# Sorted second mixture: routing in four pieces, ranks as f16 products, three groups of row slots

## The chip, the cores and the metric

The kernel runs on one core of one Trainium2 chip. The metric is the device time of one execution in microseconds (us); three executions before the change took 1872.12, 1875.68 and 1880.20 us, median 1875.68.

## What is computed

Two layers on x of 8 x 1024 tokens with 128 features. Each layer is a graph attention and a mixture of experts, both added to x. The change is in the last part, the second mixture, whose reference is, cut to what matters:

```
def _L1_ffn_ref(x, W1, b1, Wg, bg, Wd, bd):     # x: layernorm of the residual, 8192 tokens
    H = gelu(xf @ W1 + b1)                      # 128 -> 512
    probs = softmax(H @ Wg + bg)                # 8 experts
    assign = argmax(probs)
    out = 0
    for e in range(8):
        y = H @ Wd[e] + bd[e]                   # 512 -> 128
        out = out + where(assign == e, probs[:, e] * y, 0)
    return out
```

Only one expert of eight counts for a token.

## The kernel before

`experts1` computes the second mixture; everything ahead of it (prepare, two attentions, the first mixture) is the same in both kernels apart from one renamed semaphore in `prepare`. In its part of the trace it takes the last 370 us of the span.

It works in two passes over the tokens that overlap in time. **First pass**: 16 units of 4 tiles (a tile is 128 tokens). For a unit m TensorE (PE) turns the normalised tiles (`turn`), multiplies them with W1 in four parts (`hidden(m, j)`, three f16 products for one f32 product), ScalarE (ACT) takes the gelu of each part, VectorE (DVE) makes its low half (`h_low`), and PE makes the logits (`logits(m)`, 48 small matmuls). For each batch g of two units DVE finds the expert (`gate`, eight steps, ending in the one-hot `hot` and its sum `hot_sum`), and PE counts with triangular and all-ones matrices how many tokens of the same expert come earlier (`rank(g)`: 8 matmuls, and 3 more for the second batch of a segment). Four units are a **segment** of 16 tiles; there are four segments, 0 to 3.

When a segment is ranked, DVE runs `route(s)` (11 steps: where each expert's rows begin, which expert owns each sorted tile, the probabilities) and `places(g)` for its two batches (4 steps each: the row number of each token). GpSimd (POOL) then scatters the 16 tiles into `sorted_x` in DRAM, ordered by expert (`scatter`, one indirect DMA per tile).

**Second pass**: 23 sorted tiles per segment, 92 in all, each of one expert. SyncE (SP) loads rows of four tiles at a time into `xb` (a group; two groups of slots) and for each tile the expert's matrix into `wb` (320 KB, six slots; `value_load` reads the expert from the table). At a **step** n PE turns tile n+2 (`turn_tile`, L2014), multiplies tile n with W1 (`hidden_tile`, L2022, 12 f16 matmuls) and tile n-1 with its expert's matrix (`output_tile`, L2032, 4 f32 matmuls). ACT casts the turned tile and takes the gelu; DVE makes the turned tile's low half (`tile_low`, L2272), for which the turn of the next tile waits, and adds the bias (`bias_tile`, L2278). POOL gathers the results back in token order (`gather`), and DVE adds them to x (`add`).

The order is written out by hand: each engine's code runs over quarters, quarter = 4m + j, 104 of them. In a quarter come first the sorted steps of that quarter (one or two, 23 in 16 quarters, from quarter 33 on), then part j of unit m (up to quarter 63), then logits, turn or rank. On DVE the steps' `tile_low` and `bias_tile` come first, then `h_low`, `gate`, `x_low`, then `route` and `places`, then adds. `route(s)` and its `places` stand in one quarter, j = 0 of m = 4s + 5: quarters 20, 36, 52 and 68. The first tile of segment s is turned at quarters 33, 49, 65 and 81. Engines run their queues in order; a wait holds up everything behind it on that engine.

Lines of the trace: L1966 `turn`, L1976 `hidden`, L1991 `logits`, L2000 and L2002 the 8 rank matmuls, L2005 and L2007 its 3 others, L2189 `x_low`, L2194 `h_low`, L2225 the last step of `gate`, L2234 to L2254 `route`, L2262 to L2268 `places`, L1925 scatter, L1936 gather, L1901 the load of rows, L1905 the load of an expert's matrix.

## Time and profile before

| | us |
|---|---|
| three executions | 1872.12, 1875.68, 1880.20 |
| profiled execution | 1884.61, of which span 1882.8 |
| second mixture in the span | from about 1513 to the end |
| PE, first to last matmul of the sorted tiles | 1601 to 1851.5 |
| PE busy, whole span | 1528.4 (81%) |
| DVE busy | 1337.9 (71%) |
| ACT busy | 818.1 (43%) |

Times in the rows below count from the start of the span. A row of a timeline gives start, duration, engine, line, operation, and in brackets how long the engine had been idle before it and what ended that. Durations of PE overlap, since matmuls are pipelined: how long a stretch lasts is read from the starts. A tile of 128 f32 columns on PE is shown as two instructions for one matmul.

### The profile page before, as it was taken

To read this page: it belongs to the slowest core of one execution; us is meant where nothing else is said; L and a number is where in the kernel's file an instruction comes from. 1 tells how busy PE (TensorE), PEld (TensorE's weight loads), DVE (VectorE), ACT (ScalarE), POOL (GpSimd) and SP (SyncE) were. 2 spreads that over 40 slices of the span, in tenths; PEclk is the share of its full clock that TensorE was granted. 3 is DMA by queue.
4 is the path that set the end of the run, shared out by engine and by line. 5 is a ranking of instruction groups with operands and counts; after the bars stand their busy time and mean duration, and the time that the engine had idled before them with its cause. 6 is when DMAs were issued, how large, how long until landed. Compare 5 with 4: busy or idle time off the path is not lost. (4 is left out here: it accounts for less than half of the span.)

```text
span 1882.8 us, 37286 instructions
## 1 busy us (share of the span) xinstructions
PE 1528.4 (81%) x14130; PEld 804.8 (43%) x14202; DVE 1337.9 (71%) x2672; ACT 818.1 (43%) x1275; POOL 463.3 (25%) x469
## 2 busy tenths in 40 slices
PE   5769999999999399999999566788777547899882
PEld 3522222222222156666666451222222124688882
DVE  6636777777777678888887578999998556544432
ACT  2466666666666154444444260001000057565441
POOL 2340000000000125555555410200002114306434
PEclk9889999999999799999999778989999867899996
DMA  8543433333333550000000171222320120446684
GB/s 279 223 160 85 118 108 109 108 108 108 108 108 75 182 201 2 1 2 2 1 2 2 74 268 42 82 81 96 114 101 13 32 65 31 155 156 193 224 281 137
DMA packets 130165, 199.36 MB, mean 106 GB/s; under 512 B 35824, under 2 KB 83760, under 8 KB 128464
## 3 DMA queue, kind: packets, MB, share of 16 engines
q1 hardware_dynamic: 106928, 179.02, 28.9%
q10 hardware_dynamic: 18976, 9.70, 1.8%
q0 software_dynamic: 4096, 8.40, 1.5%
q8 instruction: 109, 1.79, 0.4%
q14 instruction: 56, 0.46, 0.1%
HBM read 109.50 MB, written 57.41 MB: 89 GB/s over the span
## 5 line engine op out<-in xcount | busy, mean ns | idle before, releaser
L655 ACT ACTIVATE arena<-ps 128x1024 f32<-128x1024 f32 x256 | 248.2, 1022 | 189.8 <-PE ps L582 189.8
L1242 DVE SCALAR_TENSOR_TENSOR arena<-arena,masks 128x1024 f32<-128x1024 f32 x256 | 316.6, 1307 | 8.8 <-PEq L1194 5.3
L1211 PE MATMUL ps<-arena 128*32 128x512 f32 x2048 | 247.4, 629 | 72.6 <-DVE arena L1242 72.6
L674 DVE TENSOR_SCALAR arena<-arena 128x1024 f32<-128x1024 f32 x256 | 170.1, 676 | 91.8 <-ACT arena L655 90.3
L1496 ACT ACTIVATE arena<-ps 128x512 f16<-128x512 f32 x256 | 152.1, 595 | 172.1 <-PE ps L1426 170.4
L1462 PEld LDWEIGHTS ps<-arena 128*128 128x128 f16 x3072 | 191.1, 98 | 60.1 <-DVE arena L1601 5.0
L1426 PE MATMUL ps<-arena 128*128 128x512 f16 x768 | 208.4, 382 | 6.4 <-DVE arena L1601 6.2
L1462 PE MATMUL ps<-arena 128*128 128x128 f16 x3072 | 210.9, 219 | 1.4 <-DVE arena L1601 0.7
L1601 DVE SCALAR_TENSOR_TENSOR arena<-ps,arena 128x512 f16<-128x512 f32 x256 | 172.4, 685 | 55.4 <-ACT arena L1496 54.6
L1714 POOL TENSOR_TENSOR arena<-arena 128x512 f32<-128x512 f32 (+2 forms) x192 | 157.1, 818 | 158.9 <-DVE arena L1660 148.2
L1211 PEld LDWEIGHTS ps<-arena 128*32 128x32 f32 x2048 | 62.9, 115 | 250.7 <-issue 130.2
L603 PE MATMUL ps<-arena 128*32 128x512 f32 x1024 | 126.1, 611 | 20.8 <-DVE arena L691 19.8
L790 POOL TENSOR_TENSOR arena<-arena,minus_half 128x8 f32<-128x8 f32 x8 | 15.4, 1925 | 511.4 <-DVE arena L70 511.4
L575 PE MATMUL ps<-masks,ident 128*128 128x512 bf16 x449 | 119.5, 381 | 19.9 <-ACT arena L655 10.5
L594 PE MATMUL ps<-arena,ones 128*32 128x512 f32 x1024 | 123.1, 598 | 1.2 <-DVE arena L674 1.2
L1184 POOL TENSOR_TENSOR arena<-arena 128x1024 f32<-128x1024 f32 x8 | 42.9, 5362 | 324.7 <-DMA arena<-gat_rec 324.7
L691 DVE TENSOR_TENSOR arena<-ps,arena 128x1024 f32<-128x1024 f32 x64 | 78.2, 1222 | 42.3 <-DMA arena<-rec_rows 42.2
L2032 PE MATMUL ps<-arena 128*128 128x128 f32 x736 | 107.2, 290 | 0.5 <-DVE arena L2278 0.5
L582 PE MATMUL ps<-arena 32*128 32x512 f16 x1536 | 105.8, 378 | 0.0
L575 PEld LDWEIGHTS ps<-masks,ident 128*128 128x128 bf16 x512 | 39.2, 97 | 147.4 <-ACT arena L655 103.5
L2032 PEld LDWEIGHTS ps<-arena 128*128 128x128 f32 x736 | 94.0, 200 | 0.7 <-issue 0.6
L1288 ACT ACTIVATE arena<-arena 128x1024 f32<-128x1024 f32 x8 | 8.5, 1057 | 193.8 <-POOL arena L1184 193.8
(227 smaller groups left out, 2251.7 us busy)
## 6 DMA issues: line engine op xcount, KB each, us to landing
arena<-rec_rows SPq DMA_DIRECT2D x256, 128.0 KB, 2.7
arena<-arena SPq DMA_DIRECT2D x92, 320.0 KB, 3.0
arena<-gat_rows SPq DMA_DIRECT2D x8, 2048.0 KB, 7.4
qk_parts<-arena SPq DMA_DIRECT2D x8, 1024.0 KB, 4.4
arena<-qk_parts SPq DMA_DIRECT2D x32, 256.0 KB, 2.8
gat_values<-arena SPq DMA_DIRECT2D x16, 512.0 KB, 2.9
arena<-gat_values SPq DMA_DIRECT2D x16, 512.0 KB, 8.5
sorted_x<-arena SPq DMA_DIRECT2D x12, 512.0 KB
```

Of the source, the lines that this page charges most:

```text
L575: nc.tensor.matmul(k.ps[:, BANKS[h], :], k.ident16[:], halves(k.masks[:, c, :])[half], start=True, stop=False)
L603: last = nc.tensor.matmul(k.ps[h * HS:(h + 1) * HS, CTX_BANK + half, :], buffers.v[u][:, c * P + h * HS:c * P + (h + 1) * HS], pm[:, c % S ...
L655: nc.scalar.activation(weights(c, n), k.bank2(BANKS[2 * (n % 2)]), ACT.Exp, scale=SCALE).then_inc(exp_done, 1)
L674: nc.vector.tensor_scalar(p, p, E_LO, E_HI, ALU.max, ALU.min).then_inc(clip_done, 1)
L1211: last = nc.tensor.matmul(k.ps[h * HS:(h + 1) * HS, 4 * u + bank + half, :], w[:, u, c * P + h * HS:c * P + (h + 1) * HS], halves(pm[:, 4 ...
L1242: nc.vector.scalar_tensor_tensor(out=pm[:, 4 * (c % 2) + h, :], in0=rows[:, u, h, :], scalar=small[:, u, c * H + h:c * H + h + 1], in1=edg ...
L1426: last = nc.tensor.matmul(k.ps[:, H_BANKS[c % 3], :], w1[:, wp, j * P:(j + 1) * P], xT[:, m % 4, xp, :], start=(n == 0), stop=(n == 2))
L1462: last = nc.tensor.matmul(k.bank2(bank)[:, (j // 2) * D:(j // 2 + 1) * D], h[:, n % 2, hp, j, i * P:(i + 1) * P], w2[:, wp, j, :], start=( ...
L1496: nc.scalar.activation(h[:, m % 2, 0, j, :], k.ps[:, H_BANKS[c % 3], :], ACT.Relu).then_inc(hi_done, 1)
L1601: stt(out=h[:, m % 2, 1, j, :], in0=k.ps[:, H_BANKS[c % 3], :], scalar=0.0, in1=h[:, m % 2, 0, j, :], op0=ALU.max, op1=ALU.subtract).then_ ...
L1714: tt(y[:, 0:width], y[:, 0:width], y[:, width:2 * width], ALU.add).then_inc(sum_step, 1)
L2032: last = nc.tensor.matmul(k.ps[:, Y_BANK, 0:D], hb[:, n % 2, j * P:(j + 1) * P], wb[:, n % SLOTS, j * D:(j + 1) * D], start=(j == 0), stop ...
```

## The change

DVE's `route` becomes a generator that yields four times. For segment 0 all four pieces still run in quarter 20; for segments 1 to 3 one piece runs in each of four quarters (36 to 39, 52 to 55, 68 to 71). `places` of both batches is the last piece. `logits` of the first unit of segments 1 to 3, which waits for the places of the segment before, moves from quarters 21, 37 and 53 to 24, 40 and 56. `hot` and the two matrices of `rank` become f16 (`ranks16`, a copy that ACT makes once); the 3 matmuls on `hot_sum` stay f32. `xb` has three groups of slots, and SP issues the rows of the next group ahead of the matrices of this one, except over the border of a segment. In `prepare` the semaphore `masks_made` is folded into `start_ready`, which frees one.

```diff
-    hot = a.take([2, G, E])
+    hot = a.take([2, G, E], F16)
+    ranks16 = a.take([2 * P], F16)
-    xb = a.take([2 * XGROUP, D])
+    xb = a.take([XSLOTS * XGROUP, D])
...
-            for s in range(SEGS):
-                sp.wait_ge(table_step, TABLE_STEPS * (s + 1))
-                sp.wait_ge(scattered[s % 2], 16 * SEG_TILES * (s // 2 + 1))
-                for r in range(SORTED):
-                    n = SORTED * s + r
-                    if r % XGROUP == 0:
-                        q = group(n)
-                        if q >= 2:
-                            s0, q0 = divmod(q - 2, XGROUPS)
-                            sp.wait_ge(tile_turned, SORTED * s0 + min(SORTED, XGROUP * (q0 + 1)))
...
+            def load_rows(q):
+                s, of_s = divmod(q, XGROUPS)
+                if of_s == 0:
+                    sp.wait_ge(scattered[s % 2], 16 * SEG_TILES * (s // 2 + 1))
+                if q >= XSLOTS:
+                    s0, q0 = divmod(q - XSLOTS, XGROUPS)
+                    sp.wait_ge(tile_turned, SORTED * s0 + min(SORTED, XGROUP * (q0 + 1)))
...
+            for n in range(TILES):
+                s, r = divmod(n, SORTED)
+                if r == 0:
+                    sp.wait_ge(table_step, TABLE_STEPS * (s + 1))
+                    load_rows(group(n))
+                if r % XGROUP == 0 and r // XGROUP + 1 < XGROUPS:
+                    load_rows(group(n) + 1)
...
             def rank(g):
                 pe.wait_ge(gate_step, GATE_STEPS * (g + 1))
+                pe.wait_ge(w_high, 3)
...
-                nc.tensor.matmul(ranks, before, flat, start=True, stop=False, skip_group_check=True)
+                nc.tensor.matmul(ranks, before16, flat, start=True, stop=False, skip_group_check=True)
                 for back_by in range(1, G):
-                    last = nc.tensor.matmul(ranks[:, back_by * E:G * E], ones, flat[:, 0:(G - back_by) * E],
+                    last = nc.tensor.matmul(ranks[:, back_by * E:G * E], ones16, flat[:, 0:(G - back_by) * E],
...
-                if j == 1 and 1 <= m <= UNITS:
+                if j == 1 and 1 <= m <= UNITS and (m - 1) % SEG_UNITS:
                     logits(m - 1)
+                if quarter == 5 or j == 0 and m >= 6 and (m - 2) % SEG_UNITS == 0 and m - 2 < UNITS:
+                    logits(m - 1 if quarter == 5 else m - 2)
...
+            nc.scalar.copy(ranks16, ex.ranks).then_inc(w_high, 1)
...
                 t.did(red(ends, below, AX.X, ALU.add))
+                yield
...
                 t.did(red(owner, passed, AX.X, ALU.add))
+                yield
...
                 assert t.n == TABLE_STEPS
+                yield
+                for g in range(SEG_BATCHES * s, SEG_BATCHES * (s + 1)):
+                    places(g)
+                yield
...
-                if j == 0 and m % SEG_UNITS == 1 and 1 <= m // SEG_UNITS <= SEGS:
-                    s = m // SEG_UNITS - 1
-                    route(s)
-                    for g in range(SEG_BATCHES * s, SEG_BATCHES * (s + 1)):
-                        places(g)
+                if m % SEG_UNITS == 1 and 1 <= m // SEG_UNITS <= SEGS:
+                    if j == 0:
+                        pieces = route(m // SEG_UNITS - 1)
+                    for _ in range(1 if m // SEG_UNITS > 1 else 4):
+                        next(pieces, None)
```

DVE at quarter 52, where segment 2 is routed, before (L2278 `bias_tile`, L2194 `h_low`, the rest `route`):

```order
L2278 TENSOR_TENSOR arena<-ps,arena 128x128 [waits m1_yb_stored0,m1_y_made]
L2194 TENSOR_TENSOR arena<-arena 128x512 [waits m1_gelu_done]
L2234 TENSOR_TENSOR arena<-ps,arena 128x128 [waits m1_place_step,m1_table_step,m1_ranked]
L2237 TENSOR_REDUCE arena<-arena 128x8 [waits m1_table_step]
L2239 TENSOR_TENSOR arena<-arena 128x64 [waits m1_table_step]
L2241 TENSOR_REDUCE arena<-arena 128x8 [waits m1_table_step]
L2243 TENSOR_TENSOR arena<-arena 128x8 [waits m1_table_step]
L2244 TENSOR_TENSOR arena<-arena 128x184
L2247 TENSOR_SCALAR arena<-arena 128x8 [waits m1_table_step]
L2248 TENSOR_REDUCE arena<-arena 128x23
```

and in the changed kernel, from the same place (L2296 is `bias_tile`, L2206 `h_low`, L2290 `tile_low`, L2246 to L2256 `route`):

```order
L2296 TENSOR_TENSOR arena<-ps,arena 128x128 [waits m1_yb_stored0,m1_y_made]
L2206 TENSOR_TENSOR arena<-arena 128x512 [waits m1_gelu_done]
L2246 TENSOR_TENSOR arena<-ps,arena 128x128 [waits m1_place_step,m1_table_step,m1_ranked]
L2249 TENSOR_REDUCE arena<-arena 128x8 [waits m1_table_step]
L2251 TENSOR_TENSOR arena<-arena 128x64 [waits m1_table_step]
L2253 TENSOR_REDUCE arena<-arena 128x8 [waits m1_table_step]
L2290 TENSOR_TENSOR arena<-ps,arena 128x128 [waits m1_thi_done]
L2296 TENSOR_TENSOR arena<-ps,arena 128x128 [waits m1_yb_stored0,m1_y_made]
L2290 TENSOR_TENSOR arena<-ps,arena 128x128 [waits m1_thi_done]
L2296 TENSOR_TENSOR arena<-ps,arena 128x128 [waits m1_yb_stored0,m1_y_made]
L2206 TENSOR_TENSOR arena<-arena 128x512 [waits m1_gelu_done]
L2256 TENSOR_TENSOR arena<-arena 128x8 [waits m1_table_step]
```

Two steps' `tile_low` and `bias_tile` now stand between the first four steps of `route` and the next.

PE at the first logits of segment 2 (unit 8), before, in quarter 37, ahead of the turn of the next sorted tile (L2014):

```order
L1976 MATMUL ps<-arena 128x512 [waits m1_gelu_done]
L1976 MATMUL ps<-arena 128x512 x2
L1991 MATMUL ps<-arena 128x8 [waits m1_place_step,m1_gate_step,m1_hlo_done]
L1991 MATMUL ps<-arena 128x8 x47
L2014 MATMUL ps<-ident_sb,arena 128x128 [waits m1_tlo_done,m1_xb_loaded1]
```

and in the changed kernel, in quarter 40 (L1984 `hidden(10, 0)`, L1999 `logits(8)`, L2023 `turn_tile`):

```order
L1984 MATMUL ps<-arena 128x512 [waits m1_gelu_done,m1_xlo_done]
L1984 MATMUL ps<-arena 128x512 x2
L1999 MATMUL ps<-arena 128x8 [waits m1_place_step,m1_gate_step,m1_hlo_done]
L1999 MATMUL ps<-arena 128x8 x47
L2023 MATMUL ps<-ident_sb,arena 128x128 [waits m1_tlo_done,m1_xb_loaded2]
```

The wait for the places is the same and stands three quarters later, as do the places.

SP at the border into a segment with `scattered1`, before:

```order
L1905 DMA arena<-arena 128x640
L1901 DMA arena<-sorted_x 128x4x128 [waits m1_tile_turned,m1_scattered1,m1_table_step]
L1902 TENSOR_LOAD route_table
L1902 ISA x2
L1905 ISA [waits m1_y_done]
```

and in the changed kernel:

```order
L1913 DMA arena<-arena 128x640
L1901 DMA arena<-sorted_x 128x4x128 [waits m1_tile_turned,m1_scattered1,m1_table_step]
L1901 DMA arena<-sorted_x 128x4x128 [waits m1_tile_turned]
L1910 TENSOR_LOAD route_table
L1910 ISA x2
```

The rows of two groups are now issued there; the first of them stands where it stood, behind the last matrix of the segment before and the wait for all 16 scatters.

## Rows read from the trace of the kernel before

**Rows 1.** Whom PE waited for, from 1513 us on: total, times, longest.

```profile
PE ps L2014 <- DVE arena L2272: 19.6, 7, 5.0
PE ps L2014 <- DMA arena<-sorted_x: 8.9, 5, 3.2
PE ps L2000 <- DVE arena L2225: 8.5, 4, 2.8
PE ps L1991 <- DVE place_i L2268: 2.4, 1, 2.4
```

**Rows 2.** Timeline of PE: two turns in a row of the last stretch (tiles 68, 69).

```profile
1796.25 0.27 PE L2014 MATMUL ps<-ident_sb,arena 128*128 128x128 f32 x1
...
1797.98 0.27 PE L2014 MATMUL ps<-ident_sb,arena 128*128 128x128 f32 x1
```

**Rows 3.** Timeline of PE: quarters 36 to 40, then 52 to 56.

```profile
1617.79 0.82 PE L1976 MATMUL ps<-arena 128*128 128x512 f16 x3
...
1625.31 0.45 PE L2014 MATMUL ps<-ident_sb,arena 128*128 128x128 f32 x1 [4.97 <-DVE arena L2272]
...
1642.03 0.82 PE L1976 MATMUL ps<-arena 128*128 128x512 f16 x3 [0.29 <-DVE arena L2189]
...
1691.36 0.81 PE L1976 MATMUL ps<-arena 128*128 128x512 f16 x3
...
1713.60 0.82 PE L1976 MATMUL ps<-arena 128*128 128x512 f16 x3 [0.29 <-DVE arena L2189]
```

**Rows 4.** Timeline of DVE: routing of segment 1, first row of each later piece.

```profile
1620.16 0.28 DVE L2234 TENSOR_TENSOR arena<-ps,arena 128x128 f32<-128x128 f32 x1
...
1621.31 0.17 DVE L2243 TENSOR_TENSOR arena<-arena 128x8 f32<-128x8 f32 x1
...
1622.22 0.17 DVE L2250 TENSOR_SCALAR route_table<-arena 1x23 int32<-1x23 f32 x1
...
1622.90 0.23 DVE L2262 TENSOR_TENSOR arena<-ps,arena 128x64 f32<-128x64 f32 x1
...
1624.80 0.34 DVE L2272 TENSOR_TENSOR arena<-ps,arena 128x128 f16<-128x128 f32 x1
```

**Rows 5.** Timeline of PE: rank 5, then the logits of unit 12.

```profile
1687.22 0.33 PE L2000 MATMUL ps<-arena 128*128 128x64 f32 x2
...
1688.92 0.41 PE L2005 MATMUL ps<-arena 128*128 128x64 f32 x2
...
1703.23 1.34 PE L1991 MATMUL ps<-arena 128*128 128x8 f16 x48
```

**Rows 6.** Groups by line, from 1370 us on: busy, mean ns, idle before.

```profile
L2059 ACT ACTIVATE arena<-arena 128x512 f16<-128x512 f32 x1 | 0.6, 630 | 12.8 <-DVE arena L2154 12.8
```

**Rows 7.** Timeline of POOL: last scatter of segment 0, first and last of segment 3.

```profile
1594.89 0.96 POOL L1925 DMA_INDIRECT sorted_x<-arena,place_i  x1 [0.31 <-issue]
...
1762.52 1.00 POOL L1925 DMA_INDIRECT sorted_x<-arena,place_i  x1 [23.37 <-DVE place_i L2268]
...
1781.62 0.95 POOL L1925 DMA_INDIRECT sorted_x<-arena,place_i  x1 [0.30 <-issue]
```

**Rows 8.** Timeline of SP: first loads of rows of segments 0 and 3.

```profile
1597.21 0.39 SPq L1901 DMA_DIRECT2D arena<-sorted_x  x1
...
1793.29 0.53 SPq L1901 DMA_DIRECT2D arena<-sorted_x  x1
```

**Rows 9.** Timeline of PE: a wait in the last stretch, and its last output.

```profile
1815.26 0.33 PE L2014 MATMUL ps<-ident_sb,arena 128*128 128x128 f32 x1 [3.24 <-DMA arena<-sorted_x]
...
1818.38 0.42 PE L2014 MATMUL ps<-ident_sb,arena 128*128 128x128 f32 x1
...
1850.41 1.13 PE L2032 MATMUL ps<-arena 128*128 128x128 f32 x8 [0.47 <-DVE arena L2278]
```

**Rows 10.** Windows: PE, PEld, DVE, ACT, POOL busy (instructions), PE clock, DMA share, GB/s.

```profile
1783.00:1793.00 10.00, 8.24 (x97) 8.01 (x96) 3.29 (x13) 4.06 (x9) 7.50 (x8) 1.00 1.02 331
...
1833.00:1843.00 10.00, 8.14 (x97) 7.92 (x95) 2.96 (x11) 4.06 (x9) 6.27 (x7) 1.00 0.94 304
```

More of the change, by code:

```diff
@@ L184, in prepare @@
             "weights_loaded", "consts_ready", "bias_made", "start_ready", "sign_ready", "flags_turned",
-            "masks_made", "edge_made", "stat_step", "xn_done", "pow_done", "turned", "xnT_done",
+            "edge_made", "stat_step", "xn_done", "pow_done", "turned", "xnT_done",
             "proj_done", "high_done", "low_done", "v_copied", "xb_done")]
@@ L1771, in experts1 @@
     PASSES = ((0, 0), (0, 1), (1, 0))
-    SLOTS, XGROUP, XN = 6, 4, 6
+    SLOTS, XGROUP, XSLOTS, XN = 6, 4, 3, 6
     SEG_UNITS, SEG_BATCHES = SEG_TILES // T, SEG_TILES // G
@@ L1812, in consts @@
         return ex.route[:, at_[0] - n:at_[0]]
-    before, ones = ex.ranks[:, 0:P], ex.ranks[:, P:2 * P]
+    ones = ex.ranks[:, P:2 * P]
+    before16, ones16 = ranks16[:, 0:P], ranks16[:, P:2 * P]
     key, whole = consts(E), consts(SEG_TILES)
@@ L1825, in experts1 @@
     scattered = [sem(f"scattered{i}") for i in range(2)]
-    xb_loaded = [sem(f"xb_loaded{i}") for i in range(2)]
+    xb_loaded = [sem(f"xb_loaded{i}") for i in range(XSLOTS)]
     wb_loaded = [sem(f"wb_loaded{i}") for i in range(SLOTS)]
@@ L1889, in _ @@
         def _(sp):
-            for s in range(SEGS):
-                sp.wait_ge(table_step, TABLE_STEPS * (s + 1))
-                sp.wait_ge(scattered[s % 2], 16 * SEG_TILES * (s // 2 + 1))
-                for r in range(SORTED):
-                    n = SORTED * s + r
-                    if r % XGROUP == 0:
-                        q = group(n)
-                        if q >= 2:
-                            s0, q0 = divmod(q - 2, XGROUPS)
-                            sp.wait_ge(tile_turned, SORTED * s0 + min(SORTED, XGROUP * (q0 + 1)))
-                        rows, tiles_in = sorted_rows(scr.sorted_x, s, r // XGROUP)
-                        sp.dma_start(xb[:, slot_of(n):slot_of(n) + tiles_in, :], rows).then_inc(xb_loaded[q % 2], 16)
-                    expert = sp.value_load(table[0:1, s, r:r + 1], min_val=0, max_val=E - 1)
-                    if n >= SLOTS:
-                        sp.wait_ge(y_done, n - SLOTS + 1)
-                    sp.dma_start(wb[:, n % SLOTS, :], ex.wd[:, bass.ds(expert, 1), :].rearrange("p o c -> p (o c)")
-                                 ).then_inc(wb_loaded[n % SLOTS], 16)
+            def load_rows(q):
[5 more added lines that the diff above has]
+                    sp.wait_ge(tile_turned, SORTED * s0 + min(SORTED, XGROUP * (q0 + 1)))
+                rows, tiles_in = sorted_rows(scr.sorted_x, s, of_s)
+                slot = q % XSLOTS * XGROUP
+                sp.dma_start(xb[:, slot:slot + tiles_in, :], rows).then_inc(xb_loaded[q % XSLOTS], 16)
@@ new lines, in _ @@
+            for n in range(TILES):
[5 more added lines that the diff above has]
+                    load_rows(group(n) + 1)
+                expert = sp.value_load(table[0:1, s, r:r + 1], min_val=0, max_val=E - 1)
+                if n >= SLOTS:
+                    sp.wait_ge(y_done, n - SLOTS + 1)
+                sp.dma_start(wb[:, n % SLOTS, :], ex.wd[:, bass.ds(expert, 1), :].rearrange("p o c -> p (o c)")
+                             ).then_inc(wb_loaded[n % SLOTS], 16)
@@ L1984, in logits @@
                     pe.wait_ge(gate_step, GATE_STEPS * (g - 1) + 1)
-                if m and m % SEG_UNITS == 0:
+                if m % SEG_UNITS == 0 and m:
                     pe.wait_ge(place_step, PLACE_STEPS * g)
@@ L2010, in turn_tile @@
             def turn_tile(n):
-                pe.wait_ge(xb_loaded[group(n) % 2], 16 * (group(n) // 2 + 1))
+                pe.wait_ge(xb_loaded[group(n) % XSLOTS], 16 * (group(n) // XSLOTS + 1))
                 if n:
                     pe.wait_ge(tlo_done, n)
-                nc.tensor.transpose(k.ps[:, T_BANK, 0:P], xb[:, slot_of(n), :], k.ident[:]).then_inc(tile_turned, 1)
+                nc.tensor.transpose(k.ps[:, T_BANK, 0:P], xb[:, group(n) % XSLOTS * XGROUP + n % SORTED % XGROUP, :], k.ident[:]).then_inc(tile_turned, 1)
             def hidden_tile(n):
```

6 lines of the change are left out of this document (3 added, 3 removed).

## The prediction

> **What bounds the kernel now.** Only the second mixture changes, so I read only the span from 1513 us on. First the list of whom PE waited for there [rows 1]: seven waits of a turned tile for DVE's `tile_low` (19.6 us), five for rows from DRAM (8.9), four of a rank for the gate (8.5), one of the logits for the places (2.4). Then PE's timeline: in the last stretch, where only sorted tiles are left, the turns follow each other every 1.73 us and PE has no gap [rows 2]; a step is 1.735 us and PE sets the pace. The first pass alone (to 1601) is a ring of PE, ACT and DVE in which none is full. The end is 16 gathers behind the last output and adds behind them, the same in both kernels, so what counts is when the last output ends: 1850.41 + 1.13 = 1851.54 [rows 9].
>
> Three of the seven waits for `tile_low` are long, one in each of quarters 37, 53 and 69: 4.97, 4.97 and 4.04. The reader sees why on DVE [rows 4]: between 1620.16 and 1624.80 it does route and places, 4.64 us without a break, and the next `tile_low` stands behind them; PE turns 0.51 us after that `tile_low` began [rows 3]. After such a wait PE goes on at half clock: after 3.24 us of idling the next turn came 3.12 us later, not 1.735 [rows 9].
>
> **The change part by part.** Savings are in the time of the profiled execution (span 1882.8 in 1884.61).
>
> *Routing of segment 1.* The pieces last 1.15, 0.91, 0.68 and 1.90 us [rows 4]. DVE still comes to the first at 1620.16, since `h_low` ahead of it waits for ACT. So the turn can come at 1621.31 + 0.51 = 1621.8, 3.5 earlier, after a wait of 1.4, and I expect no fall of the clock after it. From there to the end of quarter 40 are 5 steps (8.7), 4 hidden parts (2.6; the row's 0.82 overlaps the next by some 0.17 [rows 3]), a turn of four tiles (0.4, estimated from 0.27 for one, overlapping [rows 2]), and the logits of unit 8 (1.34 with overlap, 1.2 without [rows 5], moved here from quarter 37): 12.9. New waits: pieces 2 and 3 fit behind PE's work up to 0.4; the last piece stands behind `h_low` and `x_low`, the logits in quarter 40 wait for it, and behind the logits on PE stand the next turn and ACT's gelu of unit 10: with `x_low` ahead 1.8. That gives 1636.9 against 1642.03 + 0.65 before [rows 3]: **5.7 saved**. A bound from the rows: nothing if each piece stalls PE by its length and the clock still falls, 8 if no piece is seen.
>
> *Routing of segment 2.* Before, from the hidden part of quarter 52 to that of quarter 56, 1713.60 - 1691.36 + 0.65 = 22.9, against 24.9 in segment 1 [rows 3]; after, 19.2 as there. **3.7 saved** (0 to 6).
>
> *Ranks.* The 8 f32 matmuls last 1688.92 - 1687.22 = 1.70 [rows 5]. No row has an f16 matmul of this width beside changing weights; the nearest are the logits, 48 in 1.34 with 8 columns (0.028 each): 8 of them 0.22; at twice that 0.45. I take 0.35, so 1.35 less for each of 8 ranks. Ranks 3 to 7 stand where PE is the bound, but the turn behind a rank waits for a `tile_low` that DVE does after the gate, so part of it is seen again: I take 5.4 of 6.8. **5.4 saved** (0 to 6.8). The f16 one-hot costs DVE the same number of instructions on the same elements; I take 0.
>
> *First pass.* The wait of the logits for places (2.4) goes [rows 1], but the logits of unit 4 now stand between `hidden(6, 0)` and the gelu that waits for them: 1.3 back [rows 5]. Ranks 0 to 2 save 1.35 each, but `hidden` after them waits for `x_low`: 0.5 each. ACT's copy of 128x256 to f16 stands ahead of the first normalise: under the 0.63 of 128x512 [rows 6], I take 0.4. **2.1 saved** (loss of 1 to gain of 5).
>
> *Last stretch.* Two things help: the third wait for `tile_low` (4.04) is spread, and the five waits for rows (8.9) go, since none of them is at the first group of a segment and each later group is issued four steps, 6.9 us, earlier, where the longest wait is 3.24 [rows 9]. One thing hurts: the places of segment 3 come last of four pieces. Before, the first scatter began at 1762.52 [rows 7], so the lump, whose first places end 3.7 after its start (2.74 and half of 1.90 [rows 4]), began near 1758.6. Now quarters 69 to 71 with five steps (8.7) stand between, with waits of 0.8 and 0.5 where the pieces hold up `tile_low`: the first scatter begins near 1769.5. Behind it are 16 scatters, 1781.62 + 0.95 - 1762.52 = 20.05; from the end of the last to SP's load 1597.21 - 1595.85 = 1.36; from load to turn 1797.98 - 1793.29 = 4.7 [rows 2, 7, 8]. So tile 69, the first of segment 3, can't be turned before 1769.5 + 20.1 + 1.4 + 4.5 = 1795.4. PE alone would be there at 1791.8 (turn 57 at 1771.0 after the wait for the last piece, 12 steps more). **A new wait of about 3.5 us for rows stands at tile 69**, and behind it on SP the matrices of segment 3, which have 7 us to spare. From 1795.4 on: 26 steps of 1.735 and 1.4 for the half clock, 46.5, and 1.5 for DMA (below): the last output ends at 1843.4, **8.1 saved** (0 to 15). The same chain from places to first tile in segments 1 and 2 takes the same 26 us, but there the 13 steps have 8 or 9 hidden parts and three logits among them, 30 us and more, so no wait.
>
> *DMA.* With 1.735 per step a tile moves 448 KB, 264 GB/s; with a gather every 1.25 us and the stores of results about 340. The trace shows 331 GB/s at a busy share of 1.02, 304 at 0.94 [rows 10]: that is full, and I charge 1.5 us over the gathers' 30 us. The Trainium skill, "DMA: Bandwidth & Descriptors", Specifications, puts the ceiling of the fabric at 435 GB/s, which would make this charge zero and the sum 26.5; its same table has a limit of 358 for the HBM side. Here the windows decide, and the sum goes by them.
>
> Sum: 5.7 + 3.7 + 5.4 + 2.1 + 8.1 = 25.0. The span becomes 1857.8 and the profiled execution 1859.6. The median shown is 8.9 below the profiled one, so I predict 1875.7 - 25.0 = **1851 us**. About 0.5% (9.4 us) is what a measurement of this kernel can tell from no change.
>
> **The rivals.**
>
> 1. *The last stretch is free.* If the scatters of segment 3 start earlier or the rows land sooner, tile 69 doesn't wait and the clock doesn't fall: 3.5 + 1.4 + 1.5 more saved, 6.4: 1844.5. For it: segments 1 and 2 have room. Against it: 16 scatters at 1.25 us are POOL's own pace [rows 7] and nothing in the change shortens them.
>
> 2. *The pieces stall as the lump did.* If DVE has no room in these quarters, each piece shows in full (4.64 a segment) and only the half-clock spells go. Then segments 1 and 2 save 3 together, the last stretch 1.5, ranks and first pass 7.5: 12, 1864. For it: `h_low` comes late behind ACT in each of these quarters, and the last piece is seen by logits and turn. Against it: in quarters 38 and 39 a step, a hidden part and the turn of a unit, 2.8 us of PE's work, stand between a piece and the turn that waits for it.
>
> 3. *The f16 ranks save nothing*, since every rank's successor waits for DVE or ACT anyway: 5.4 less, 1856.5. For it: four of eight ranks already wait for the gate [rows 1].
>
> 4. *Slower.* Many short waits instead of one long one keep PE's clock at its half level through quarters 36 to 40, 52 to 56 and 68 to 72: 7 steps each at 3.12 instead of 1.735 [rows 2, 9], 9.7, and 5 hidden parts at 1.3, 3.2 in two of them: 35 us more than forecast, 1886. It decides once waits of the length here (0.4 to 1.8) drop the clock. Against it: the window from 1833 holds 1.86 us of idling and a granted clock of 1.00 (the level of 2.4 GHz) [rows 10]; only after 3.24 did it fall [rows 9].
>
> **How the numbers follow.** Forecast with tile 69 waiting 0.58 (own range 1845 to 1858), rival 1 0.14, rival 2 0.15, rival 3 0.09, rival 4 0.04. The range, 1838 to 1865, reaches past rival 1 by the unknown of the ranks and the first pass and to rival 2. Faster by over 0.5% (below 1866.3): forecast, 1, 3 and two thirds of 2, 0.90; within 0.5%: 0.06; slower by over 0.5%: 0.04.
>
> **What would show it.** Right: no wait of PE over 2 us for `tile_low` in quarters 37, 53 and 69; ranks of 8 matmuls in about 0.35 us; no wait for rows except one of 2 to 5 us at tile 69, with the first scatter of segment 3 some 25 us ahead of it; POOL busy without a break from there to the gathers of segment 1. Wrong: a turn at tile 69 without wait (rival 1), waits of a microsecond at most pieces (rival 2), waits for the expert's matrix at `output_tile`, or PE's clock below 1 in windows of quarters 36 to 40.

## The result

The changed kernel takes 1854.85 us (median of 4, 1847.75 to 1856.74) against 1874.18 for the kernel before: a ratio of 0.989, 95% interval 0.9856 to 0.9925. That is 19.3 us less, where 25.0 were forecast. In a second set of runs it was 1845.25 against 1866.46, 0.9891 (0.9869 to 0.9913). The profiled execution took 1856.05 with a span of 1854.0, 28.8 less than before; 7.0 of that lies ahead of the second mixture, whose first matmul starts at 1512.85 instead of 1519.84 with the same code up to there. Times in the mixture are therefore counted from its first matmul to its last output: **331.7 before, 310.2 after**, 21.5 less. The 331.7 come from one execution, the longest of the kernel before (1884.61, median 1874.18); under ranks_alone stands what that does to differences against it.

Whom PE waited for, from 1513 us on (total, times, longest, as in [rows 1]):

```profile
PE ps L1984 <- DVE arena L2201: 20.4, 11, 4.5
PE ps L2023 <- DVE arena L2290: 9.0, 8, 1.9
PE ps L2023 <- DMA arena<-sorted_x: 7.6, 2, 4.5
PE ps L2009 <- DVE arena L2237: 6.3, 4, 2.4
...
PE ps L1999 <- DVE place_i L2286: 2.8, 2, 1.4
```

Line numbers have moved: L1984 is `hidden`, L2201 `x_low`, L2023 the turn, L2290 `tile_low`, L2009 the first matmul of a rank, L1999 the logits. The waits for `tile_low` are down from 19.6 to 9.0, none over 1.9. Of the five row waits of [rows 1] none is left, and two new ones stand at the first tile of a segment (tiles 0 and 69). The logits now wait for the places twice, 1.4 each. And the waits of `hidden` for `x_low` have grown to 20.4; before, in a line that [rows 1] leave out, they were 11.9:

```profile
PE ps L1976 <- DVE arena L2189: 11.9, 8, 2.5
```

Timeline of PE: a rank and then quarters 36 to 40 (answers to [rows 5] and the first half of [rows 3]):

```profile
1603.89 0.19 PE L2009 MATMUL ps<-arena 128*128 128x64 f16 x1
1603.91 0.32 PE L2011 MATMUL ps<-arena 128*128 128x56 f16 x7
1604.09 0.41 PE L2014 MATMUL ps<-arena 128*128 128x64 f32 x2
...
1606.53 0.81 PE L1984 MATMUL ps<-arena 128*128 128x512 f16 x3
...
1611.31 0.30 PE L2023 MATMUL ps<-ident_sb,arena 128*128 128x128 f32 x1 [1.87 <-DVE arena L2290]
...
1621.46 1.11 PE L2041 MATMUL ps<-arena 128*128 128x128 f32 x8
1622.86 0.82 PE L1984 MATMUL ps<-arena 128*128 128x512 f16 x3 [0.29 <-DVE arena L2201]
...
1625.09 1.34 PE L1999 MATMUL ps<-arena 128*128 128x8 f16 x48 [1.41 <-DVE place_i L2286]
1626.29 0.31 PE L2023 MATMUL ps<-ident_sb,arena 128*128 128x128 f32 x1
1626.44 0.84 PE L2031 MATMUL ps<-arena 128*128 128x128 f16 x12
1627.12 1.78 PE L2041 MATMUL ps<-arena 128*128 128x128 f32 x8
1628.69 1.49 PE L1984 MATMUL ps<-arena 128*128 128x512 f16 x3
```

The 8 matmuls of a rank take 0.20 us (1603.89 to 1604.09) instead of 1.70. From the hidden part of quarter 36 to the end of the logits of unit 8 it is 19.8 us (1606.53 to 1626.29) against 24.9. The last two rows show what was not expected: after the 1.41 of waiting, 8 output matmuls go from 1.11 to 1.78, three hidden ones from 0.82 to 1.49: the clock has fallen. The granted clock is 1.00 from 1622 to 1625 and 0.67 from 1626 to 1630.

The start of segment 3, on POOL, SP and PE: its first and last scatter, its first load of rows, and the turns of tiles 68, 69 and 70, then the last output (answers to [rows 2, 7 to 9]):

```profile
1748.67 1.00 POOL L1933 DMA_INDIRECT sorted_x<-arena,place_i  x1 [14.51 <-DVE place_i L2286]
...
1767.73 0.95 POOL L1933 DMA_INDIRECT sorted_x<-arena,place_i  x1 [0.30 <-issue]
```

```profile
1772.35 0.94 SPq L1901 DMA_DIRECT2D arena<-sorted_x  x2
```

```profile
1769.15 0.27 PE L2023 MATMUL ps<-ident_sb,arena 128*128 128x128 f32 x1
1775.50 0.48 PE L2023 MATMUL ps<-ident_sb,arena 128*128 128x128 f32 x1 [4.45 <-DMA arena<-sorted_x]
1778.87 0.42 PE L2023 MATMUL ps<-ident_sb,arena 128*128 128x128 f32 x1
...
1821.93 1.13 PE L2041 MATMUL ps<-arena 128*128 128x128 f32 x8 [0.48 <-DVE arena L2296]
```

This is the forecast chain, 26.8 us from first scatter to turn, and behind it a step of 3.37 us at the lower clock.

Windows (columns as in [rows 10]) around that wait and twenty microseconds later:

```profile
1774.00:1784.00 10.00, 8.50 (x74) 8.35 (x75) 2.19 (x9) 2.86 (x7) 4.62 (x5) 0.66 0.90 289
1794.00:1804.00 10.00, 10.00 (x125) 9.95 (x123) 5.17 (x20) 5.18 (x12) 3.78 (x4) 1.00 1.00 331
```

The granted clock is 0.66 in the first. With DMA at a share of 1.00 and 331 GB/s, PE is busy all of the second window at full clock.

### The profile page after: what moved, and what is told of

The parts are those of the page before. It is cut to its first block and busy times, and to the rows that moved or that the text cites. A ratio compares the mean times of both kernels' runs of the same rounds, so it can differ in the third digit from the quotient of the medians.

```text
span 1854.0 us, 37167 instructions
## 1 busy us (share of the span) xinstructions
PE 1511.7 (82%) x14066; PEld 791.7 (43%) x14138; DVE 1340.2 (72%) x2672; ACT 818.0 (44%) x1276; POOL 449.7 (24%) x469
## 5 line engine op out<-in xcount | busy, mean ns | idle before, releaser
L1242 DVE SCALAR_TENSOR_TENSOR arena<-arena,masks 128x1024 f32<-128x1024 f32 x256 | 320.4, 1322 | 6.2 <-PEq L1194 5.3
L1211 PE MATMUL ps<-arena 128*32 128x512 f32 x2048 | 244.9, 623 | 70.8 <-DVE arena L1242 70.8
L1714 POOL TENSOR_TENSOR arena<-arena 128x512 f32<-128x512 f32 (+2 forms) x192 | 157.2, 819 | 158.4 <-DVE arena L1660 147.7
L603 PE MATMUL ps<-arena 128*32 128x512 f32 x1024 | 124.8, 605 | 20.6 <-DVE arena L691 19.8
L575 PE MATMUL ps<-masks,ident 128*128 128x512 bf16 x449 | 120.0, 382 | 20.1 <-ACT arena L655 10.2
L1184 POOL TENSOR_TENSOR arena<-arena 128x1024 f32<-128x1024 f32 x8 | 27.1, 3394 | 332.0 <-DMA arena<-gat_rec 332.0
L1933 POOL DMA_INDIRECT sorted_x<-arena,place_i x64 | 65.0, 1015 | 109.0 <-DVE place_i L2286 90.7
```

Of the source, the lines that this page charges most:

```text
L575: nc.tensor.matmul(k.ps[:, BANKS[h], :], k.ident16[:], halves(k.masks[:, c, :])[half], start=True, stop=False)
L603: last = nc.tensor.matmul(k.ps[h * HS:(h + 1) * HS, CTX_BANK + half, :], buffers.v[u][:, c * P + h * HS:c * P + (h + 1) * HS], pm[:, c % S ...
L1211: last = nc.tensor.matmul(k.ps[h * HS:(h + 1) * HS, 4 * u + bank + half, :], w[:, u, c * P + h * HS:c * P + (h + 1) * HS], halves(pm[:, 4 ...
L1242: nc.vector.scalar_tensor_tensor(out=pm[:, 4 * (c % 2) + h, :], in0=rows[:, u, h, :], scalar=small[:, u, c * H + h:c * H + h + 1], in1=edg ...
L1714: tt(y[:, 0:width], y[:, 0:width], y[:, width:2 * width], ALU.add).then_inc(sum_step, 1)
```

## The experiments

All profiles are cut at the same places. "T28" is the turn of tile 28, counted from the mixture's first matmul in that execution; the tiles are the turns of PE's timeline counted in order (23 to a segment). The last column but one is PE's wait ahead of the turn of tile 69. All columns but the last come from one execution of each kernel; the two executions of the changed kernel differ by 3.5 in the sum, so a difference of that size between two kernels needs more than the sum to stand on.

| kernel | to T28 | T28 to T51 | T51 to T69 | T69 to last output | sum | wait at 69 | ratio of medians, 95% |
|---|---|---|---|---|---|---|---|
| before | 172.2 | 65.9 | 40.1 | 53.6 | 331.7 | none | 1 |
| changed | 161.6 | 63.0 | 38.0 | 47.6 | 310.2 | 4.45 | 0.989 (0.9856 to 0.9925) |
| changed, again | 162.0 | 59.8 | 37.4 | 47.5 | 306.7 | 3.80 | 0.9891 (0.9869 to 0.9913) |
| ranks_alone | 163.0 | 64.2 | 40.8 | 50.1 | 318.1 | none | 0.9937 (0.9913 to 0.9960) |
| pieces_alone | 165.2 | 63.3 | 36.7 | 50.3 | 315.5 | 0.96 | 0.9956 (0.9936 to 0.9975) |
| rows_alone | 168.6 | 66.4 | 40.2 | 46.9 | 322.0 | 2.77 | 0.9956 (0.9933 to 0.9979) |
| lump_back | 163.0 | 64.2 | 39.4 | 45.0 | 311.5 | 1.47 | 0.9930 (0.9905 to 0.9956) |
| ranks_f32 | 164.9 | 65.9 | 37.0 | 46.5 | 314.3 | 3.49 | 0.9940 (0.9919 to 0.9962) |
| lump_seg3 | 162.9 | 59.8 | 39.9 | 45.0 | 307.6 | 1.36 | 0.9910 (0.9884 to 0.9935) |
| logits_41 | 161.6 | 59.8 | 37.4 | 47.5 | 306.3 | 3.85 | 0.9891 (0.9858 to 0.9925) |
| places_third | 158.4 | 59.3 | 35.6 | 46.6 | 299.9 | 2.45 | 0.9890 (0.9847 to 0.9933) |
| places_third_5 | 159.4 | 59.3 | 35.4 | 46.6 | 300.7 | 2.29 | 0.9865 (0.9838 to 0.9891) |
| places_second3 | 158.6 | 59.3 | 36.3 | 45.0 | 299.3 | 2.32 | 0.9857 (0.9833 to 0.9881) |
| busy_waits | 159.6 | 61.4 | 37.3 | 45.5 | 303.7 | none | 0.9861 (0.9837 to 0.9885) |

### The parts one by one

**ranks_alone** is the kernel before with the f16 ranks only:

```diff
-    hot = a.take([2, G, E])
+    hot = a.take([2, G, E], F16)
+    ranks16 = a.take([2 * P], F16)
...
+                pe.wait_ge(w_high, 3)
-                nc.tensor.matmul(ranks, before, flat, start=True, stop=False, skip_group_check=True)
+                nc.tensor.matmul(ranks, before16, flat, start=True, stop=False, skip_group_check=True)
...
+            nc.scalar.copy(ranks16, ex.ranks).then_inc(w_high, 1)
```

> The kernel before with nothing but the f16 ranks (f16 one-hot, f16 matrices, the copy on ScalarE). I measure the mixture from its first matmul (column sums of W1) to the end of the last output: 331.7 us before, 310.2 with the whole change. Theory (ranks are on the path where PE is the bound, and half hidden in the first pass): 8 matmuls fall from 1.70 to about 0.25 us, and the mixture to 331.7 - 6.5 = 325. Rival (each rank's successor waits for DVE or ACT anyway): 330 to 332.

13.6 less in the mixture, where 6.5 were expected; 9.9 in the median (1871.11 to 1861.21). Up to T51 all eight ranks have run, at 1.5 us saved each 12.0 in sum, and 238.0 became 227.2: 10.9 less. None of it goes into the wait for the gate ahead of four ranks, 8.5 as before. Of the 4.5 that the first three ranks save, 1.8 are left at T0. From T0 to T51 stand five ranks, 7.5, and 9.1 are saved.

The 1.6 beyond the 7.5 are hardly the ranks'. From turn 6, behind the lump's long wait, to turn 8 it takes 10.4 us in the kernel before, 8.6 in rows_alone, where the lump and the f32 ranks are the same, and 8.1 here. The wait is 4.97 or 4.98 in all three; in the ten microseconds behind it the granted clock is 0.53, 0.78 and 0.83. So how long the clock stays low behind one and the same wait varies, and the profile of the kernel before holds a long case: its 331.7 is probably some microseconds too long, and so is what each kernel seems to save up to T28. Between rows_alone and lump_back (below), which differ in the ranks alone, T0 to T51 goes from 153.8 to 147.4: 6.4.

**pieces_alone** is the changed kernel with f32 ranks and two groups of row slots, loaded as before:

```diff
-    SLOTS, XGROUP, XSLOTS, XN = 6, 4, 3, 6
+    SLOTS, XGROUP, XSLOTS, XN = 6, 4, 2, 6
-    hot = a.take([2, G, E], F16)
+    hot = a.take([2, G, E])
...
+                if r % XGROUP == 0:
                     load_rows(group(n))
-                if r % XGROUP == 0 and r // XGROUP + 1 < XGROUPS:
-                    load_rows(group(n) + 1)
```

> The kernel before with nothing but the routing in four pieces and the moved logits; ranks f32, two groups of slots loaded as before. Theory: segments 1 and 2 save 5 and 1.5 us as in the changed kernel, and the last stretch saves nothing, since tile 69 stays bound by places, 16 scatters and the load of rows: 331.7 - 7.5 = 324, with a wait for rows of at least 3 us at tile 69. Rival (the pieces stall PE in sum as the lump did): 329 to 332. Second rival (the last stretch gains too): 318.

The 324 are missed: 315.5, nearest to the second rival, though only 10.1 less in the median (1861.02), and the wait at tile 69 is 0.96 instead of 3 or more. From T0 to T28 it is 85.0 instead of 90.7, the 5.7 forecast for segment 1, but 87.5 in rows_alone, with the lump and f32 ranks as before; T28 to T51 gives 2.6 of the 3.7. The last stretch gains too, since the wait for `tile_low` at tile 52 goes from 4.04 to 0.43. The wait at tile 69 is short because the other row waits, which remain here, have already held PE back (1.98 at tile 66); in ranks_f32 below, without them, it is 3.49.

**rows_alone** is lump_back (next) with f32 ranks as well, which leaves only the third group of slots and the earlier loads of the change:

> The kernel before with nothing but three groups of slots and rows loaded one group earlier. Theory: the five waits for rows (8.9 us) and one half-clock spell (1.4) go, no new ones come, and no output waits for its expert's matrix: 331.7 - 10 = 321.5. Rival (DMA is full in the last stretch, so the waits move to the matrices or stay at half): 326 or more.

The five row waits are gone and 9.7 us with them (9.2 in the median). But one nobody forecast stands at tile 69: 2.77, although here the places of segment 3 come in one lump and early.

**lump_back** is the changed kernel with all four pieces in one quarter and the logits where they were:

```diff
-                if j == 1 and 1 <= m <= UNITS and (m - 1) % SEG_UNITS:
+                if j == 1 and 1 <= m <= UNITS:
                     logits(m - 1)
-                if quarter == 5 or j == 0 and m >= 6 and (m - 2) % SEG_UNITS == 0 and m - 2 < UNITS:
-                    logits(m - 1 if quarter == 5 else m - 2)
...
-                    for _ in range(1 if m // SEG_UNITS > 1 else 4):
+                    for _ in range(4):
```

> The changed kernel with route and places of each segment in one quarter again and the logits at their old quarters; ranks f16 and three groups of slots stay. Theory (parts about additive, the pieces worth 6.6 in segments 1 and 2 and little in the last stretch, where an earlier scatter frees tile 69): 331.7 - 6.5 - 10 = 315, no wait for rows at tile 69. Rival (the pieces carry half of the whole gain): 321.

311.5 instead of 315, with a wait of 1.47 at tile 69 that was not expected. So on top of ranks and rows, the pieces bring 2.5 to 5.3 up to T51 (227.2 against 224.7 and 221.8) and 1.4 to 2.0 from there to tile 69, and then 2.6 are given back: from tile 69 on lump_back needs 45.0, which is 26 steps of 1.73, the changed kernel 47.6. This rests on one execution of lump_back, 1851.28 long, and its median is 1858.66. By the medians it saves 12.5 and the changed kernel 19.3 and 21.2; so what the pieces are worth in all, 1 to 5 us by the table and 7 to 9 by the medians, is not settled.

**ranks_f32** is the changed kernel with the ranks in f32 (ranks_alone's diff the other way round):

> The changed kernel with ranks in f32 as before. Theory: ranks 3 to 7 cost 1 us each and the first pass 1: 310.2 + 6 = 316, less what tile 69 takes back, since the ranks all lie ahead of its wait but so do the places: no less. Rival (ranks don't matter): 311.

From T0 to T51 149.8, against 141.3 in the changed kernel's second profile and 144.5 in its first; the ratio is 0.9940 where the changed kernel's is 0.9891, and the intervals don't touch. The f16 ranks are worth 4 to 8 us of the mixture inside the change too.

The three parts alone save 0.63%, 0.44% and 0.44%, 1.5% in sum; together 1.1%, a difference that the intervals don't separate. In the table the gap is wider (39.5 against 21.5 and 25.0), and it stands at two places. One is T0 to T28, where even rows_alone is 3.2 shorter than the kernel before, with the same ranks and routing: 1.8 of that is the long half-clock stretch of the one profile before, and all three parts are credited with it. The other is from T69 on, where ranks_alone and pieces_alone, which keep the old loads of rows, are already 3.5 and 3.2 shorter: their row waits came out shorter, so that gain too is counted three times. A smaller part is at T0, where the scatter chain binds: the parts save 1.8, 1.3 and 0.4 up to there, the whole 1.35 and 1.0.

### What holds tile 69

**lump_seg3** does the routing of segment 3 in one quarter, that of segments 1 and 2 in pieces:

```diff
-                    for _ in range(1 if m // SEG_UNITS > 1 else 4):
+                    for _ in range(1 if 1 < m // SEG_UNITS < 4 else 4):
```

> The changed kernel with the routing of segment 3 alone in one quarter (68) again. Theory: its first scatter comes 8 us earlier, the wait at tile 69 (4.45, and about 1.7 at half clock) goes, and a wait of 4 for tile_low with 1.3 at half clock comes back at quarter 69 in place of 1.5 in small ones: 310.2 - 6.1 + 3.8 = 308. Rival (the wait at tile 69 is DMA's): 314.

The wait for `tile_low` at tile 52 is back (3.92), the wait at tile 69 down to 1.36, though it was expected to go, and no clock falls behind it: 45.0 to the last output. Up to T51 it runs like the changed kernel's second profile (222.7 and 221.8), so that is the one to compare: pieces in segment 3 save 2.6 from T51 to tile 69 (37.4 against 39.9) and lose 2.5 behind it. In the third segment the pieces are worth almost nothing.

**places_third** makes the places the third piece and the table the fourth, so that the scatters start a quarter earlier and the logits behind the last piece wait for nothing:

```diff
+                for g in range(SEG_BATCHES * s, SEG_BATCHES * (s + 1)):
+                    places(g)
+                yield
...
-                for g in range(SEG_BATCHES * s, SEG_BATCHES * (s + 1)):
-                    places(g)
-                yield
...
-                dve.wait_ge(table_step, TABLE_STEPS * (g // SEG_BATCHES + 1))
+                dve.wait_ge(table_step, TABLE_STEPS * (g // SEG_BATCHES) + 8)
```

> The changed kernel with the last two pieces swapped: places run in the third quarter (38, 54, 70), the table and the probabilities in the fourth. Mixture 310.2 us with the whole change. Theory (tile 69 is bound by the end of the places): the first scatter of segment 3 starts 3.5 to 4 us earlier, the wait at tile 69 falls from 4.45 to below 1 and the clock stays at its full level, 5.5 saved there; the logits in quarters 40 and 56 no longer wait, 1 to 3 more: 303. Rival (DMA or the load of rows binds tile 69): the wait stays at 3 or more, 308 to 310.

**places_third_5** is the same kernel, timed beside the changed one:

> Places in the third quarter, as the run of this kernel before, now in five rounds beside the changed kernel. Theory: mixture 300 to 303 us against 308 to 310, wait at tile 69 about 2.5, and a median 6 to 10 below the changed kernel's. Rival (that gain was one lucky execution): within 3 of it.

**places_second3** goes one further in segment 3: its first two pieces in quarter 68, the places in 69.

```diff
-                    for _ in range(1 if m // SEG_UNITS > 1 else 4):
+                    for _ in range(4 if m // SEG_UNITS == 1 else 2 if quarter == 68 else 1):
```

> As places in the third quarter, and in segment 3 the first two pieces together in quarter 68, so that its places run in quarter 69, one more quarter earlier. Theory (tile 69 is bound by the places): its wait goes from 2.45 to 0 or near it, the clock stays, 2.4 and up to 1.6 saved, 0.9 lost at the double piece: mixture 297 to 299. Rival (the load of rows binds): the wait stays above 1.5, 300 to 301.

All three profiles are 6 to 7 us shorter in the mixture than the better profile of the changed kernel. Of that some 3 stand from T10 to T28 (50.9 in each, against 53.9), where the logits of unit 8 no longer wait and the clock stays, and some 3 behind T51. The medians of places_third_5 and places_second3 are 5.9 and 7.3 less in the same set (1839.40 and 1837.94 against 1845.25). The intervals of their ratios still overlap with that of the changed kernel; of single executions, only the longest of places_second3 (1843.52) is above the shortest of the changed kernel (1843.10). The ratio of places_third, from another set, is the same as the changed kernel's (0.9890). Which of the two orders is the better can't be told either. But the wait at tile 69 stayed at 2.3 to 2.5, where at first less than 1 was expected, and with the places a quarter earlier 0 or near it. The rows of places_second3 say why. POOL's last scatter of segment 3; SP's matrix load of tile 68, and the load of tile 69's rows; DVE's bias add of tile 62; PE's turns 65, 68 and 69, with the output of tile 62 behind the first:

```profile
1746.14 0.96 POOL L1933 DMA_INDIRECT sorted_x<-arena,place_i  x1 [0.30 <-issue]
```

```profile
1749.49 0.29 DVE L2296 TENSOR_TENSOR arena<-ps,arena 128x128 f32<-128x128 f32 x1 [1.03 <-PE ps L2041]
```

```profile
1751.15 0.52 SPq L1913 DMA_DIRECT2D arena<-arena  x1
1751.78 1.39 SPq L1901 DMA_DIRECT2D arena<-sorted_x  x1
```

```profile
1747.56 0.27 PE L2023 MATMUL ps<-ident_sb,arena 128*128 128x128 f32 x1
...
1748.35 1.11 PE L2041 MATMUL ps<-arena 128*128 128x128 f32 x8
...
1752.77 0.27 PE L2023 MATMUL ps<-ident_sb,arena 128*128 128x128 f32 x1
...
1756.98 0.33 PE L2023 MATMUL ps<-ident_sb,arena 128*128 128x128 f32 x1 [2.32 <-DMA arena<-sorted_x]
```

The scatters' last issue is over at 1747.10, 4.7 us before the load leaves, and SP's list of waits has none for the scatters here (one of 4.3 in the changed kernel, one of 2.0 in places_third_5). What it has stood behind is **its own order**: the matrix of tile 68 is loaded into the slot of tile 62 and waits for that tile's bias add, which comes a step after the turn of tile 65 (1749.49 against 1747.56). So the rows of tile 69 leave at 1751.78, only 1.0 us ahead of the turn of tile 68, and right behind the matrices (320 KB each) they take 5.2 us to the turn. rows_alone shows the same floor with other numbers. POOL's last scatter, SP and PE there:

```profile
1768.67 0.95 POOL L1931 DMA_INDIRECT sorted_x<-arena,place_i  x1 [0.30 <-issue]
```

```profile
1778.37 0.52 SPq L1911 DMA_DIRECT2D arena<-arena  x1
1779.00 1.15 SPq L1899 DMA_DIRECT2D arena<-sorted_x  x2
```

```profile
1785.21 0.33 PE L2020 MATMUL ps<-ident_sb,arena 128*128 128x128 f32 x1 [2.77 <-DMA arena<-sorted_x]
```

The load leaves 9.4 us after the last scatter's end and right behind a matrix load. The four-step lead that the change gives to a group of rows isn't given to the first group of a segment, and the kernel before hid that: there PE stood 1.76 us for rows at tile 66, behind the bias add that lets the matrix go, and the load came 3.0 us ahead of the turn of tile 68 [rows 2, 8]. The rows had shown it: at segment 3 that load left 10.7 us after the end of the last scatter (1782.57 to 1793.29 [rows 7, 8]), at segment 0 1.4. Not tried: a load of a segment's first rows ahead of the matrices before it.

### The clock after short waits

**logits_41** moves the logits of units 8 and 12 a quarter later, from behind the last piece to the quarter after it:

```diff
+                if quarter == 5 or quarter == 24:
+                    logits(0 if quarter == 5 else 4)
+                if j == 1 and m in (10, 14):
+                    logits(m - 2)
...
-                if quarter == 5 or j == 0 and m >= 6 and (m - 2) % SEG_UNITS == 0 and m - 2 < UNITS:
-                    logits(m - 1 if quarter == 5 else m - 2)
```

> The changed kernel with the logits of units 8 and 12 one quarter later still, in quarters 41 and 57 with those of the next unit. Theory: the two waits of 1.41 for the places go, but the turn that stands next on PE waits for a tile_low behind the same places, so about 0.5 each stays, and the half-clock spell behind them goes: 310.2 - 3 = 307. Rival (the wait only changes its place): 310.

The wait only moved to the turn behind, which stands after a `tile_low` that the last piece holds up:

```profile
1607.12 0.30 PE L2023 MATMUL ps<-ident_sb,arena 128*128 128x128 f32 x1 [1.87 <-DVE arena L2292]
1620.93 0.30 PE L2023 MATMUL ps<-ident_sb,arena 128*128 128x128 f32 x1 [1.44 <-DVE arena L2292]
```

From T10 to T28 53.8, as in the changed kernel. The last piece is seen by PE whoever stands first behind it. That the mixture comes out at 306.3, near the theory's 307, says nothing for it: the changed kernel itself has 306.7 below.

**after_again** is the changed kernel once more, beside the next one:

> The changed kernel itself once more, beside the three below on one chip, to tell what in its trace is fixed and what varies. Theory (the clock falls after some waits of 1.4 to 1.9 us and not after others, by chance): the waits stand where they stood, 1.87 at tiles 6 and 29 and 3.5 to 4.5 at tile 69; from the turn of tile 28 to that of tile 51 it takes between 59.8 (no fall) and 63.0 us. Rival (fixed): 63.0 again. Median 18 to 21 below the kernel before.

The waits are nearly the same, except 3.80 at tile 69; from T28 to T51 it needs 59.8 instead of 63.0, and lump_seg3 and logits_41, with the same code there but for the place of the logits, also 59.8. So the theory holds: the fall is not fixed. Of the eight profiles with a wait of 1.87 at tile 29 two show a fall behind it, the first of the changed kernel and that of busy_waits.

**busy_waits** lets PE multiply on through three of the waits, with results that nothing reads:

```diff
+                if m in (8, 12):
+                    keep_busy(6)
...
+            def keep_busy(times):
+                for _ in range(times):
+                    nc.tensor.matmul(k.ps[:, X_BANK, :], ones16, w1[:, 0, :], start=True, stop=True)
...
+                if n == 3 * SORTED:
+                    keep_busy(18)
```

> The changed kernel with matmuls without use, whose output nobody reads, put into three waits of PE: 18 of 512 columns ahead of the turn of tile 69, 6 each ahead of the first logits of units 8 and 12. They show what the half clock behind those waits costs. Theory: the clock stays at its full level there; from the turn of tile 69 to the end 45.0 us instead of 47.6, and 1 to 2 us less between the turns of tiles 10 and 28: mixture 4 to 5 below the changed kernel's beside it. Rival (the spells cost nothing, or the matmuls themselves delay the work): no shorter, or longer.

Windows of after_again, around the logits of unit 8 and from before tile 69's turn on:

```profile
1615.00:1625.00 10.00, 8.30 (x138) 6.83 (x138) 5.87 (x24) 3.30 (x8) 6.78 (x7) 0.83 0.46 157
1760.00:1770.00 10.00, 6.20 (x44) 5.88 (x44) 1.65 (x6) 1.74 (x5) 6.16 (x7) 0.66 0.78 249
```

and of busy_waits, the same stretches (its mixture starts 1.9 us later):

```profile
1615.00:1625.00 10.00, 9.68 (x160) 7.75 (x159) 6.41 (x24) 4.72 (x11) 6.19 (x6) 1.00 0.53 180
1760.00:1770.00 10.00, 10.00 (x95) 7.85 (x92) 2.64 (x10) 3.12 (x7) 6.82 (x8) 1.00 0.72 232
```

The granted clock is 1.00 in both places instead of 0.83 and 0.66. From tile 69 to the last output it is 45.5 instead of 47.5, from T10 to T28 52.4 instead of 53.9, in sum 3.0 us less in the mixture, where 4 to 5 were expected (part of the gain is lost between T28 and T51, 61.4, where the clock fell after the 1.87 at tile 29, a wait left as it was). Both profiles of the changed kernel agree within 0.1 on the 53.9 and the 47.5, so 1.4 and 2.0 us of what the two waits cost were the clock behind them, not the waits. That the medians differ by 4.0 (1841.28 against 1845.25) fits, but their intervals overlap.

## Why the prediction was right, point by point

The forecast was 1851, the measurement 1854.85, and the second profile's mixture is 25.0 shorter than before. That this is the forecast to the figure is luck: the medians fell by 19.3 and 21.2, the profile before is a long one, and terms that were too high and too low cancelled.

- **Long waits for `tile_low`: right.** 4.97, 4.97 and 4.04 became 1.87 (forecast 1.4), 1.87, and 0.29 and 1.09 at tiles 52 and 57.
- **Segment 1: 5.7 forecast, 5.1 measured**; **segment 2: 3.7 forecast**, 1.5 in the first profile and 3.1 in the second. The base of these sums is uncertain: the lump takes 24.9 and 22.9 us before, but 23.1 and 23.0 in rows_alone, 22.5 and 24.2 in lump_back. And behind segment 1's stretch the clock falls, which takes 1.4 back. In the first profile quarters 52 to 56 took 21.4 us, because the clock fell after the 1.87, and it fell again after the 1.41 of the logits of unit 12:

```profile
1673.83 0.81 PE L1984 MATMUL ps<-arena 128*128 128x512 f16 x3
...
1678.60 0.45 PE L2023 MATMUL ps<-ident_sb,arena 128*128 128x128 f32 x1 [1.87 <-DVE arena L2290]
1678.84 1.49 PE L2031 MATMUL ps<-arena 128*128 128x128 f16 x12
1680.12 2.01 PE L2041 MATMUL ps<-arena 128*128 128x128 f32 x8
```

  In lump_seg3, with the same code up to here, it did not:

```profile
1675.45 0.30 PE L2023 MATMUL ps<-ident_sb,arena 128*128 128x128 f32 x1 [1.87 <-DVE arena L2290]
1675.59 0.84 PE L2031 MATMUL ps<-arena 128*128 128x128 f16 x12
1676.27 1.11 PE L2041 MATMUL ps<-arena 128*128 128x128 f32 x8
```

  The step that failed is "I expect no fall of the clock after it". The prediction's ground was the window with 1.86 us of idling and a granted clock of 1.00 [rows 10], and it read that window rightly: the idling was one wait, and the turn behind it came 1.79 later, at full clock.

```profile
1841.26 0.33 PE L2014 MATMUL ps<-ident_sb,arena 128*128 128x128 f32 x1 [1.86 <-DMA arena<-sorted_x]
...
1843.05 0.27 PE L2014 MATMUL ps<-ident_sb,arena 128*128 128x128 f32 x1
```

  But one wait without a fall does not rule out a fall behind the next of the same length. It is rival 4's mechanism at a tenth of its price: 3.2 us in this stretch (63.0 against 59.8 from T28 to T51), not 35 in all, since the clock comes back within a few steps.
- **Ranks: under-sized.** 0.20 us for 8 f16 matmuls, not 0.35, so 1.5 saved each; and of the part that was to be "seen again" at the next turn little was: 6.4 (rows_alone to lump_back) to 9.1 (ranks_alone) us from T0 to T51, where five ranks give 7.5 and 5.4 were forecast. **Pieces: over-sized** on top of that, as far as these profiles show: 2.5 to 5.3 instead of 9.4 up to T51, and 4.1 between rows_alone and ranks_f32 (234.9 to 230.8), though pieces_alone gives 9.6 against the long profile before. The two errors cancelled: up to T51 16.9 were forecast and 13.4 and 16.2 measured. Rival 3 falls with ranks_alone.
- **First pass: 2.1 forecast, T0 comes 1.35 earlier, and a wait was left out.** The chain from scatters to turn was worked out for segments 1 to 3, not for segment 0. Its load of rows at 1589.95 stands 1.4 behind the last scatter, 77.1 after the mixture's first matmul where it was 77.4 before, and PE waits there:

```profile
1592.98 0.48 PE L2023 MATMUL ps<-ident_sb,arena 128*128 128x128 f32 x1 [3.12 <-DMA arena<-sorted_x]
```

  Behind the first three ranks `hidden` waits 1.11, 0.44 and 1.15 for `x_low`, about what the sum needs: 2.1 comes out if each rank keeps 0.5. But at 1571.28 it waits 4.49, where before PE waited 2.35 for the places and then 1.37 for `x_low`. So the wait for the places, which the sum let go, moved to `x_low`.
- **Last stretch: 8.1 forecast, 8.1 measured** (T51 to the last output, 93.7 to 85.6), and by the named mechanism, with two terms of its chain off in opposite directions. The wait at tile 69 was 4.45 and 3.80, forecast 3.5. Its chain: 16 scatters 20.0 (forecast 20.1), from there to the load 3.67 (1.4, read at segment 0), load to turn 3.15 (4.5): 26.8 against 26. The clock behind it cost 2.4 to 2.6, forecast 1.4. The charge of 1.5 for DMA was not needed: at a share of 1.00 and 331 GB/s PE keeps its 1.73 a step. By the ceiling that the Trainium skill, "DMA: Bandwidth & Descriptors", Specifications, states (435 GB/s) it would have been zero, and the trace agrees with that side.
- **Rival 1 fails by its mechanism.** Earlier scatters don't free tile 69: behind SP's order it still waits 2.3 to 2.5 in places_third and places_second3, and 1.4 to 2.8 in the three kernels that route segment 3 in one lump with the earlier loads. "PE alone would be there" left SP out; the forecast held only because the scatters bound later than SP did.
- **Rival 2 falls in the sum, less so in its mechanism**: PE waits 1.87 and 1.41 for the pieces of a segment, 3.3 of its 4.64; from T28 to T51 it takes 63.0 and 59.8 with pieces, 64.2 with the lump. Its 3 us saved in segments 1 and 2 are inside the 2.5 to 5.3 above; it is the last stretch, 8.1 and not 1.5, that it had wrong.

What stays open: what decides whether the clock falls after one and the same wait of 1.87 us, and how long it then stays low.

## What to carry to other kernels

When a lump of work on one engine is cut into pieces, put first the piece that starts a long chain (here places, 16 scatters, a load), not the one that comes first in the formula: that alone was worth 6 to 7 us in the mixture, about half of it because the logits that need the places no longer wait. Where a transfer is issued from a queue with other waiting transfers in it, follow the queue's own order for the first item of each group as well as for the later ones; taking a wait away moves the limit to what stands next in that queue. And price a wait of PE with the clock behind it: here the clock added 1.4 to 2.6 us to single waits of 1.4 to 4.5.

## What the runs showed of the hardware that was not expected

A single wait of PE of 1.41 us is followed by a stretch at half clock (1.2 GHz instead of 2.4) at the logits of unit 8 in both profiles of the changed kernel; waits of 1.87 and 1.41 in the next segment are followed by one in the first profile and not in the second, with 3.2 us between the two, and a wait of 1.86 in the kernel before is followed by none. Useless matmuls through a wait kept the granted clock at 1.00 in both windows of busy_waits. And the time from the last scatter's issue to the load that waits for it was 1.4 us at segment 0, where no matrices are loaded yet, and 3.0 to 4.4 at segment 3 (the changed kernel's profiles, places_third and places_third_5), where they are; whether the matrices are the cause was not tested.
